# Clearing before the first layer norm, more warm-up products, and later issue of the later loads

## The diff under test

The clearing `zero0` stands ahead of `rstd0` in GpSimd's order. Ten warm-up products (eight before) run before the wait for `stat0`, six (three before) between it and `x0`, four (four before) after `x0`. SyncE waits for `wsl0` before it issues the load of `w2` and the ten loads behind it. The fills are given as a count and a bank (`*4.1` is four products into bank 1) and wait only until that bank is emptied, where before they waited for all banks of the product that follows; there are 13 of them in five places, where there were 8 in three.

```diff
 TENSOR_ORDER = """
-warm0@ ... warm10@ x0@0 warm11@ warm12@ warm13@ warm14@
+warm0@ ... warm15@ x0@0 warm16@ warm17@ warm18@ warm19@
...
-... ss3_1@1736*3 sx2_3@2450 z2@3 ss3_0@6251 sx2_2@4073*2 ...
-ss3_3@1457 sx3_1@3260 pw2_2@4 ss3_2@1253 sx3_0@6740*3 ...
-... at3_1@0 at3_0@7 ut2@3 y3_1@6 y3_0@1
+... ss3_1@1736*4.1 sx2_3@2450 z2@3 ss3_0@6251 sx2_2@4073*3.4 ...
+ss3_3@1457 sx3_1@3260*1.3 pw2_2@4 ss3_2@1253 sx3_0@6740*4.6 ...
+... at3_1@0*1.0 at3_0@7 ut2@3 y3_1@6 y3_0@1
...
 POOL_ORDER = """
-rstd0 zero0 bvc0 wvl0 wll0 ...
+zero0 rstd0 bvc0 wvl0 wll0 ...
...
-LATER_WARM = {8: "stat0"}
+LATER_WARM = {10: "stat0"}
...
             sp.dma_start(qk_rest_sb[:, 2], qk_rest[2]).then_inc(loaded["qkw3"], 16)
+            sp.wait_ge(*done("wsl0"))
             sp.dma_start(w2_sb[:, :, :], w2).then_inc(loaded["w2"], 16)
...
                 if name in fills_of:
-                    to = room(name)[0]
-                    for _ in range(fills_of[name]):
-                        pe.matmul(to[:, 0:P], ident[:, :], ident[:, :], start=True, stop=True)
+                    count, b = fills_of[name]
+                    before = [use for use in bank_uses[b] if tensor_names.index(use[0]) < tensor_names.index(name)]
+                    wait_for(pe, emptied_by(*before[-1]))
+                    for _ in range(count):
+                        pe.matmul(psum[:, b, 0:P], ident[:, :], ident[:, :], start=True, stop=True)
```

More of the change, by code:

```diff
@@ L30 @@
 TENSOR_ORDER = """
[L31 to L40, removed]
@@ L41 @@
-ss3_3@1457 sx3_1@3260 pw2_2@4 ss3_2@1253 sx3_0@6740*3 ht3_0@5 ab2_0@2 ht3_1@3 sh3_1@4 pw3_1@1 sx3_3@2764 pw3_0@0
-sx3_2@5143 ab2_1@2 z3@0 at2@6 pw3_3@7 pw3_2@3 ab3_0@2 gx3@1 ab3_1@5 y2@4 at3_1@0 at3_0@7 ut2@3 y3_1@6 y3_0@1
+warm0@ warm1@ warm2@ warm3@ warm4@ warm5@ warm6@ warm7@ warm8@ warm9@ warm10@ warm11@ warm12@ warm13@ warm14@ warm15@
+x0@0 warm16@ warm17@ warm18@ warm19@ qk0_0@1 qk0_1@2 qk0_2@3 qk0_3@4 v0_0@5 v0_1@6 sc0_0@70 sc0_2@21 sc0_1@35 f0_1@6
+f0_0@7 qk0_4@4 pt0@0 qk0_6@3 pt1@7 pt2@2 pt3@5 pt4@0 sc0_3@76 sc0_4@24 x1@5 qk0_5@1 z0@0 qk0_7@3 cut0@5 v0_3@7 qk1_1@0
@@ new lines @@
+v0_2@4 pt6@1 r0_0@5 pt5@2 pt7@3 sc0_5@64 sc0_6@57 sc0_7@21 pv0_0@3 pv0_1@4 pt8@6 pt9@3 pt13@7 r0_1@5 pt12@0 qk1_2@6
+qk1_0@3 v1_2@1 qk1_3@5 r0_3@7 pt10@2 pt15@0 pt14@1 r0_2@3 pt11@4 sc1_2@26 sc1_0@17 sc1_1@34 pv0_3@0 pv0_2@1 sc1_3@52
+pt16@0 qk1_5@4 o0_0@3 qk1_4@7 o0_1@ pt17@1 pt18@5 pt20@0 ut0@4 pt21@6 sc1_4@37 sc1_5@21 r1_1@4 pt19@5 qk1_7@0 f1_1@6
+v1_3@4 f1_0@3 x2@1 qk1_6@5 v1_0@2 k2_1@6 h2_1@1 h2_0@7 q2_1@0 v1_1@3 q2_0@5 k2_0@4 r1_0@6 pt24@7 pt22@2 pt23@5 pt25@6
+sc1_6@43 sc1_7@02 pv1_0@5 pv1_1@1 ss2_1@0756 z1@2 pt26@4 r1_2@1 pt27@3 pt30@7 pt29@2 pt31@6 pt28@5 r1_3@1 ss2_0@3472
@@ new lines @@
+pv1_2@6 pv1_3@1 o1_0@5 sh2_0@3 ss2_3@4760 o1_1@ sx2_1@1234 ut1@7 sx2_0@6504 w2@7 ap0@2 ht2_1@3 ss2_2@5672 ht2_0@0 x3@1
+pw2_1@5 k3_0@4 h3_0@2 q3_0@1 q3_1@6 h3_1@7 sh2_1@4 pw2_0@2 k3_1@5 ss3_1@1736*4.1 sx2_3@2450 z2@3 ss3_0@6251
+sx2_2@4073*3.4 pw2_3@2 w3@6 sh3_0@0 ss3_3@1457 sx3_1@3260*1.3 pw2_2@4 ss3_2@1253 sx3_0@6740*4.6 ht3_0@5 ab2_0@2
+ht3_1@3 sh3_1@4 pw3_1@1 sx3_3@2764 pw3_0@0 sx3_2@5143 ab2_1@2 z3@0 at2@6 pw3_3@7 pw3_2@3 ab3_0@2 gx3@1 ab3_1@5 y2@4
+at3_1@0*1.0 at3_0@7 ut2@3 y3_1@6 y3_0@1
@@ L67 @@
 POOL_ORDER = """
-rstd0 zero0 bvc0 wvl0 wll0 rstd1 wsl3 wsl2 wd0_0 wvl1 wd0_1 wd0_3 wd0_2 wd1_1 rstd2 wd1_0 tp2_1 tp2_0 st2_1 st2_0
+zero0 rstd0 bvc0 wvl0 wll0 rstd1 wsl3 wsl2 wd0_0 wvl1 wd0_1 wd0_3 wd0_2 wd1_1 rstd2 wd1_0 tp2_1 tp2_0 st2_1 st2_0
 wd1_2 tp2_3 st2_3 tp2_2 hr2 wd1_3 hw2_1 lnb0 hw2_0 st2_2 rstd3 st3_1 st3_0 tp3_2 tp3_3 hr3 st3_3 st3_2 hw3_1 hw3_0 gb3
@@ L143, in gated_blocks @@
     banks_of = {n: [int(b) for b in banks.partition("*")[0]] for n, _, banks in (w.partition("@") for w in TENSOR_ORDER)}
-    fills_of = {w.partition("@")[0]: int(w.partition("*")[2]) for w in TENSOR_ORDER if "*" in w}
+    fills_of = {w.partition("@")[0]: [int(n) for n in w.partition("*")[2].split(".")] for w in TENSOR_ORDER if "*" in w}
     for i in ITEMS0:
```

## What the kernel has to compute

```python
x = L0_attn_y                              # 16 x 256 x 128
xn = _layernorm(x)
s = _L0_attn_ref(xn, Wq, bq, Wk, bk, Wv, bv, Wo, bo)    # softmax attention, 16 heads of 64
g = _silu(relu(xn @ w1 + b1) @ w2 + b2)                 # 128 -> 512 -> 128
x = x + s * g
xn = _layernorm(x)
s = _L1_attn_ref(xn, ...)                  # 16 heads of 8; each weight is alpha * sign(W)
h = gelu(xn @ absmean(W_fc).T)             # absmean: weights -1, 0, 1
g = _silu((_layernorm(h) * ln_w + ln_b) @ absmean(W_proj).T)
x = x + s * g
```

## Where the time went without the edit

| what | before |
|---|---|
| median of three runs | 141.86 us (141.55 to 153.41) |
| the profiled execution | 142.06 us, span of its slowest core (core 2) 140.5 us |
| span of cores 0, 3, 5, 6 | 137.1, 137.3, 137.3, 138.0 us |
| span of cores 1, 2, 4, 7 | 139.8, 140.5, 140.2, 140.1 us |
| first query and key product starts, core 0 / core 2 | 11.03 / 13.88 us |
| TensorE busy, core 2 | 123.6 us (88%) |
| VectorE / ScalarE busy, core 2 | 111.4 us (79%) / 100.9 us (72%) |
| granted TensorE clock, core 2, 119 to 126 us | 0.79 |
| DMA share, core 2, 14 to 21 / 21 to 28 us | 0.97 / 0.16 |
| wait of VectorE for the first rows, core 2 | ends at 6.85 us |

### Profiler output for the unedited kernel

How to read it: one execution, slowest core, us unless ns; L and a number is a source line. 1 busy time by engine, 2 the same in 40 slices (tenths; PEclk the granted TensorE clock), 3 DMA queues, 4 the chain that set the end, 5 groups by cost and what they waited for, 6 DMA issues and landing times.

```text
span 140.5 us, 4270 instructions; the slowest of 8 cores (137.1 to 140.5 us)
## 1 busy us (share of the span) xinstructions
PE 123.6 (88%) x1222; PEld 99.7 (71%) x1222; DVE 111.4 (79%) x254; ACT 100.9 (72%) x285; POOL 42.9 (31%) x53
## 2 busy tenths in 40 slices
PE   5446999999999999999999999899798877599981
PEld 5436989789978995889988769666665644384650
DVE  0068389999699899938999699989899998918373
ACT  2114489999999987799999997201999867576830
POOL 2064374103001300002011996660105783300040
PEclk9999999999999999999999999999999999959999
DMA  1978992000000000000000000000000000000002
GB/s 48 142 281 330 190 339 101 2 0 5 0 5 2 0 0 7 0 5 2 0 0 5 5 0 5 2 5 0 0 0 7 0 0 0 5 2 0 5 2 75
DMA packets 3190, 5.53 MB, mean 39 GB/s; under 512 B 352, under 2 KB 1504, under 8 KB 3168
## 3 DMA queue, kind: packets, MB, share of 16 engines
q1 hardware_dynamic: 2736, 4.20, 10.3%
q10 hardware_dynamic: 432, 1.07, 2.8%
HBM read 5.00 MB, written 0.26 MB: 37 GB/s over the span
## 4 chain that ended last, share of the span: by engine, by line
PE 73%; DVE 9%; issue 7%; DMA 4%; ACT 4%; DVEq 1%; POOL 1%; ACTq 0%; POOLq 0%
PE psum L525 10%; PE psum L547 10%; PE psum L514 9%; PE psum L475 6%; PE psum L600 5%; PE psum L476 5%; PE psum L477 5%; DMA x_rows<-y 4%; PE psum L690 3%; PE psum L576 3%; PE psum L677 2%; ACT probs_t L866 2%; DVE max_wide L1092 2%; PE psum L700 2%; DVE xn L1063 2%
## 5 line engine op out<-in xcount | busy, mean ns | idle before, releaser
L860 ACT ACTIVATE probs<-psum,neg_max 128x256 f32<-128x256 f32 x64 | 30.1, 507 | 2.2 <-DVE neg_max L1084 1.9
L866 ACT ACTIVATE probs_t<-psum 128x512 f32<-128x512 f32 x32 | 16.9, 609 | 14.8 <-PE psum L677 14.8
L1084 DVE TENSOR_REDUCE neg_max<-psum 128x2 f32<-128x512 f32 x32 | 20.8, 682 | 2.9 <-PE psum L514 2.8
L1092 DVE TENSOR_REDUCE max_wide<-psum 128x2 f32<-128x512 f32 x32 | 20.3, 680 | 0.1
L409 POOL TENSOR_TENSOR inv_wide<-row_inv,ones 128x256 f32<-128x256 f32 x8 | 5.0, 624 | 39.7 <-DVE row_inv L1098 35.9
L525 PE MATMUL psum<-ident,probs 128*128 128x128 f32 x128 | 16.9, 274 | 0.0
L860 ACT ACTIVATION_READ_ACCUMULATOR probs<-psum,neg_max 128x1 f32 x64 | 15.3, 239 | 0.0
L525 PEld LDWEIGHTS psum<-ident,probs 128*128 128x128 f32 x128 | 14.3, 141 | 1.4 <-issue 0.6
L547 PE MATMUL psum<-probs_t,v_rows 128*32 128x256 f32 x256 | 14.6, 380 | 0.4 <-DVE probs_t L968 0.4
L797 ACT ACTIVATE probs_t<-psum 128x512 f32<-128x512 f32 x22 | 12.8, 630 | 0.7 <-PE psum L525 0.6
L547 PEld LDWEIGHTS psum<-probs_t,v_rows 128*32 128x32 f32 x256 | 8.3, 110 | 5.4 <-issue 0.7
(11 more groups left out here) (206 smaller groups left out, 324.8 us busy)
## 6 DMA issues: line engine op xcount, KB each, us to landing
qk_rest_sb<-qk_rest SPq DMA_DIRECT2D x2, 256.0 KB, 9.0
wv_raw<-wv ACTq DMA_DIRECT2D x1, 512.0 KB, 8.3
wo_t<-wo SPq DMA_DIRECT2D x1, 512.0 KB, 10.8
wqk_xt<-wqk_t SPq DMA_DIRECT2D x1, 512.0 KB, 13.4
wqk_x<-wqk_rows SPq DMA_DIRECT2D x1, 512.0 KB, 14.1
qk_first_sb<-qk_first ACTq DMA_DIRECT2D x1, 274.0 KB, 6.3
x_rows<-y SPq DMA_DIRECT2D x2, 128.0 KB, 7.7
qk_rest_sb<-qk_rest ACTq DMA_DIRECT2D x1, 256.0 KB, 9.9
```

Source lines behind the costliest of these rows:

```text
L860: last = act.activation(probs[:, h % RP, t, :], src[:, t * TOKENS:(t + 1) * TOKENS], ACT.Exp, bias=neg_max[:, h, t:t + 1], accum_out=row_s ...
L866: act.activation(to, src, ACT.Exp).then_inc(own, 1)
L1084: dve.tensor_reduce(neg_max[:, h, :], src.rearrange("p (t k) -> p t k", t=TILES), AX.X, ALU.max, negate=True).then_inc(own, 1)
L1092: dve.tensor_reduce(max_wide[:, seq_of(i), u // 2, :, at], src.rearrange("p (t k) -> p t k", t=TILES), AX.X, ALU.max, negate=True).then_in ...
```

## Measured

The kernel now needs 3.9% less time.

The changed kernel takes 136.51 us (median of all four runs, 135.42 to 148.28) against 141.81 us before (median of all four). The ratio is 0.961, with a 95% interval of 0.952 to 0.969. In some executions several cores ran at a mean granted clock of about 0.83 (the 148.28 us here, with 135.42, 136.16 and 136.87 us in the other three); apart from medians called medians of all, the ratios, times and stretches given here are those of the other executions and cores. The profiled execution took 135.42 us; its slowest core, core 5, has a span of 133.9 us.

A forecast was written before the change was run, and what follows sets the result against it. The prediction took a latency chain, not an engine, to bound the kernel's start; terms of 2.0 + 0.3 + 0.45 + 0.4, about 3.2 us, took 141.86 to 138.7 us, with 137.0 to 140.4 us holding it 8 times in 10.

The forecast's parts named there:

- The clearing: At the start, clearing first lets GpSimd work during the load, not beside sequence 0's normalised rows: 2.0 us gained.
- The first product: First query and key product, at 13.88 us on core 2 before, should come near 11.5 us.
- The clock at the start: Warm-ups with shorter gaps bring full clock earlier: some ten first products 0.09 us less each, 0.9 us, half counted.
- The fills: Five more fills fall into waits and may lift the clock of 0.79 between 119 and 126 us: 0.4 us.
- The loads: Later loads start after about 10 us, should land before 25 us, ahead of users near 28 us: nothing counted.
- The way to the other side: Against a gain over 2%: six cold warm-ups delay the transpose to 10.5 us, eating 0.9 us; clock gives nothing: 140.2 us.

## Looking back

### Why the prediction was right and wrong

The prediction was 138.7 us with a range from 137.0 to 140.4 us; the time is 136.5 us. The direction was right and the forecast gain too small: 3.2 us were forecast and 5.3 us measured. The largest part of the measured gain comes from the filler products (fills) near the end: they now wait for one bank of the accumulator memory instead of four, and there are five more of them. Together this takes 2.9 us out of the second layer (38.43 us to 35.54 us). With the old wait put back alone, every core lost 2.2 to 3.7 us of it; with the old numbers alone, five of eight cores lost nothing and three lost 1.0 to 5.2 us. The clearing of two tensors ahead of the first layer norm, which takes out 2.1 us at the start, is next.

**The clearing: right.** The prediction took 2.0 us from the normalised rows, since GpSimd clears two tensors beside them, and moved that clearing under the load. The rows went from 2.68 us to 0.60 us, and with the clearing put back alone the first product came 2.1 us later again. The Trainium skill, page "SBUF — State Buffer", section "Who interferes with whom", says that a VectorE `tensor_scalar` in a two-port mode and a GpSimd instruction take one pair of ports in turn, and that the one that comes second is blocked for the whole of the other's instruction. The trace agrees: on core 2 of the kernel before, one of the two VectorE instructions took 2,609 ns, and the pair ended at 11.60 us, just behind the end of the second memset at 11.46 us.

**The first product: right.** It was forecast near 11.5 us on a core whose rows land at 6.85 us and came at 11.59 us on a core whose rows land at 6.83 us.

**The clock at the start: the mechanism was right, the size was off.** The prediction found 0.9 us in earlier full clock, and counted half of it, since the engines that feed TensorE should bound it next. On that pair of cores the stretch from the first product to the transpose of the second update became 1.5 us shorter (84.29 us to 82.82 us), so nothing was lost behind it, and the halving had no ground: this term was 1 us too small. Half clock lasted for about fifteen products before (13.9 to 17.4 us), not ten, and each took 0.21 us instead of 0.12 us: that is 1.4 us. This term is a matter of when the rows land. With the warm-ups of before put back alone, two cores with rows at 4.1 us lost nothing, and two with rows at 5.35 and 6.99 us lost 1.1 to 1.7 us. The Trainium skill, page "TensorE: Matmul & The Clock Gate", Part 1, says that the gate has a half and a full level and that activity of TensorE releases it. The rows agree: near the end of the kernel before, the granted clock is 1.00 and then 0.50 in whole stretches, and on the cores whose rows land late, more warm-ups brought the full level forward. At the start the level is read from the pitch, 0.21 us or 0.12 us, since the recorded clock stays at 1.00 there on core 2 of the kernel before.

**The fills: the step that failed.** "The five more fills fall into waits; they may lift the clock of 0.79 between 119 and 126 us, and I count 0.4 us" is the term that was mis-sized; it measured 2.9 us (38.43 us to 35.54 us from the transpose of the second update to that of the last). It looked at the number of fills and passed over the changed wait. Before, a fill waited until all four banks of the next product were free. So it ran after the wait that it was to bridge, and the product stood behind it: 1.41 us idle, then six fill instructions of 0.91 us, then the product. Now it waits for one bank, which is free about 1.1 us earlier: 0.29 us of idle time instead of 1.41 us. With the wait and the numbers of before put back together, three cores kept the clock and were still 1.24 us slower, which is the part of fills that stand on the chain; on four more the clock fell to half and cost another 1.5 us. With the numbers of before and the new wait, five of eight cores kept the whole gain; with the new numbers and the wait of before, no core had it, and the stretch was 37.7 us on four cores and 39.2 us on the other four. So the wait counts on every core, and behind the new wait the numbers decide how many cores lose the clock. For the kernel, which is as slow as its slowest core, the two weigh about the same: 138.0 and 138.8 us with the old wait alone, 138.6 us (median of four executions) with the old numbers alone, against 136.2 us (median of three) for the changed kernel. The profile before showed the first part: an idle time of 1.41 us directly ahead of the fills is the sign that they don't bridge it.

**The loads: no gain, as forecast, but a small cost that was overlooked.** The prediction counted nothing for the later loads, as they should land before their users near 28 us. With their early issue put back alone the kernel took 134.88 us, so the early issue costs nothing that can be seen. Held back, the load of `wproj_raw` is first used at 24.1 us on core 5 and lands in time there (issued at 14.1 us, 7.0 us to landing). On core 6 it takes 11.1 us to land, ScalarE waits 0.89 us for it, and the core is late by that much. Four cores of the variants wait 0.2 to 1.1 us in the same way; with the early issue none does.

**The way to the other side: seen in part.** The prediction feared that the six warm-up products between the wait for the first statistics and the transpose would hold the transpose back and eat 0.9 us. On the pair of cores compared they did not (2.96 us from the rows to the transpose, 2.93 us at best). On three cores of the changed kernel it is 3.10 to 3.21 us, and in four variants single cores show 3.64 to 3.69 us. There TensorE is still busy with warm-ups when the normalised rows are ready, so 0.2 to 0.75 us is lost. It was too small a loss against 5.3 us.

**What stays open.** On the pair of cores the terms add up to 6.6 us, as the spans do (140.5 to 133.9 us), but the medians differ by 5.3 us. Two more executions of the changed kernel took 136.16 and 136.87 us and left no trace. In the traces that there are, a single core can still lose the clock in the second layer, for 3.1 us on one core with the warm-ups put back, or wait for a late load. That fits, but isn't shown for those executions. That the old numbers of fills lose the clock more often rests on four executions of that kernel and one chip.

### What to carry to other kernels

A filler product should wait for less than the product it stands before. Look at the idle time ahead of the fillers: if the long wait ends there, they add their own length to the chain and leave the gap unbridged. Once they sit inside the gap they cost nothing here, and more of them kept the clock on more cores. A time that is set by the slowest of eight cores has to be judged by all eight: a change can be worth nothing on five of them and 2 us for the kernel. Clearing that nobody needs soon belongs under the first load, not beside the first critical VectorE instruction, and work whose length depends on the clock should be priced on the core whose data lands last. Before holding a load back, look for its first user on every core and not only on the slowest.

### What the runs showed of the hardware that was not expected

- One and the same gap lets the clock fall on some cores and not on others. With the fill wait put back, TensorE was idle for 1.26 us on core 0 and 1.25 us on core 1 ahead of the same eight fill instructions; behind it the transposes took 0.65 us on one and 1.11 us on the other, and the eight cores split four to four.
- A VectorE instruction of 340 ns that started beside a GpSimd memset of 0.95 us was held up until that memset and the next one, of 1.81 us and right behind it, were both over (2,609 ns in all), and not only for the one that was under way.
- The first 128 KB of rows land between 4.0 and 7.0 us, and on the cores of one execution 1.8 to 2.9 us apart, whether the later loads are queued early or late. In the changed kernel these 2.7 us carry through to the end: from the landing to the end, seven of the eight cores lie within 0.6 us (126.8 to 127.4 us).
